# Attention over hyperedges: VectorE's operations of one row block interleaved with those of its neighbours

**Profiler page.** How to read it: one execution, slowest core, us unless ns; L and a number is a source line. 1 busy time by engine, 2 the same in 40 slices (tenths; PEclk the granted TensorE clock), 3 DMA queues, 4 the chain that set the end, 5 groups by cost and what they waited for, 6 DMA issues and landing times. The chain is left out here.

```text
span 3746.7 us, 95006 instructions
## 1 busy us (share of the span) xinstructions
PE 3193.1 (85%) x24282; PEld 2884.5 (77%) x24282; DVE 2374.5 (63%) x6785; ACT 1813.1 (48%) x4465; POOL 1413.8 (38%) x1422
## 2 busy tenths in 40 slices
PE   0617999959887999999799999969999993598887
PEld 0315777738674999999599999959999993597766
DVE  4766888852436666666666666656666666896553
ACT  1224555526304666666466666636666662574000
POOL 0001222200003777776277777727777771000000
PEclk9557898869997999999899999989999997798989
DMA  1004666628443777777377777727777771320434
GB/s 28 1 2 138 211 211 209 210 100 292 178 156 106 214 214 213 214 214 206 96 214 214 214 214 214 214 84 213 214 214 214 214 214 29 101 94 27 176 130 152
DMA packets 468805, 615.53 MB, mean 164 GB/s; under 512 B 53572, under 2 KB 408319, under 8 KB 468603
## 3 DMA queue, kind: packets, MB, share of 16 engines
q1 hardware_dynamic: 403704, 426.06, 36.8%
q0 software_dynamic: 61280, 167.27, 16.6%
q10 hardware_dynamic: 3744, 21.28, 1.4%
HBM read 510.26 MB, written 104.16 MB: 164 GB/s over the span
## 5 line engine op out<-in xcount | busy, mean ns | idle before, releaser
L1669 POOL DMA_INDIRECT l_msg_got<-send_rows,l_msg_idx x1272 | 1261.3, 992 | 545.8 <-issue 488.2
L1810 ACT ACTIVATE l_msg_hid_t<-l_msg_ps,l_b 128x256 f32<-128x256 f32 x1254 | 527.1, 471 | 632.1 <-PE l_msg_ps L1760 632.1
L1769 PE MATMUL l_msg_ps<-l_w,l_msg_hid_t 128*128 128x128 f32 x4992 | 657.8, 274 | 0.0
L1769 PEld LDWEIGHTS l_msg_ps<-l_w,l_msg_hid_t 128*128 128x128 f32 x4992 | 610.5, 191 | 0.0
L1754 PE MATMUL l_msg_ps<-l_msg_edge,l_we_h 128*128 128x256 f32 x2508 | 603.7, 303 | 0.0
L1710 DVE TENSOR_TENSOR l_agg<-l_agg,l_msg_ps_a 125x256 f32 x627 | 263.9, 421 | 308.7 <-issue 308.1
L1697 DVE TENSOR_TENSOR l_msg_msg_b<-l_msg_ps,l_b 128x256 f32<-128x256 f32 x624 | 264.9, 425 | 300.6 <-PE l_msg_ps L1769 298.8
L1214 PE MATMUL l_spread_ps<-l_spread_parts,l_spread_at 125*125 125x384 bf16 x2500 | 430.3, 331 | 28.4 <-DMA l_spread_at<-a_cols 23.7
L1754 PEld LDWEIGHTS l_msg_ps<-l_msg_edge,l_we_h 128*128 128x128 f32 x2508 | 433.5, 191 | 0.0
L1214 PEld LDWEIGHTS l_spread_ps<-l_spread_parts,l_spread_at 125*125 125x125 bf16 x2500 | 341.3, 139 | 95.2 <-DMA l_spread_at<-a_cols 24.3
L1748 PE MATMUL l_msg_ps<-ident,l_msg_got 128*128 128x128 f32 x2508 | 379.7, 274 | 36.6 <-DMA l_msg_got<-send_rows,l_msg_idx 36.6
(11 more groups left out here) (330 smaller groups left out, 4850.0 us busy)
## 6 DMA issues: line engine op xcount, KB each, us to landing
l_msg_edge<-edges SPq DMA_DIRECT2D x636, 256.0 KB
l_spread_at<-a_cols SPq DMA_DIRECT2D x75, 800.0 KB, 4.3
edges<-encode_both SPq DMA_DIRECT2D x100, 500.0 KB, 6.4
l_msg_rel_b<-rel_rows SPq DMA_DIRECT2D x636, 64.0 KB
encode_raw<-in_edge_attr SPq DMA_DIRECT2D x100, 250.0 KB
l_msg_got<-send_rows,l_msg_idx POOLq DMA_INDIRECT x1272
a_cols<-l_spread_at ACTq DMA_DIRECT2D x25, 800.0 KB
l_spread_a<-a_rows SPq DMA_DIRECT2D x25, 782.0 KB
```

The costliest lines, as they stand in the source:

```text
L1669: pool.indirect_dma_start(got[m][:, h, :], None, p_dram, bass.IndirectOffsetOnAxis(ap=idx[m][:, h:h + 1], axis=0)).then_inc(gathered[m], 16)
L1769: ins = nc.tensor.matmul(ps2[q][:, h, 0:D], hid_t[q][:, c, h * 128:(h + 1) * 128], M.w2[:, c, :], start=(c == 0), stop=(c == 1))
L1810: ins = nc.scalar.activation(hid_t[q][:, c, :], ps1[q][:, c, :], ACT.Relu, bias=M.b1[:, c:c + 1])
```

**Starting point.**

| what | value |
|---|---|
| time before, median of 3 runs | 3748.01 us (3745.70 to 3754.14) |
| the profiled execution's own time | 3748.45 us |
| its span in the profile | 3746.7 us |
| granted TensorE clock, mean of the span | 0.913 |
| first membership to last addition to x in the attention | 3205.22 to 3444.59 us |
| 3297 to 3333 us (36 us within the attention): TensorE busy | 33.68 us |
| same stretch: VectorE busy | 33.63 us |
| same stretch: ScalarE busy | 25.12 us |
| same stretch: DMA share, granted clock | 0.26, 1.00 |

**Task.**

```python
def _L2_gnn_ref(node_feats, hyperedge_index, num_hyperedges, W):
    node_idx = hyperedge_index[0]
    he_idx = hyperedge_index[1]
    gathered = node_feats[node_idx]
    scores = jnp.einsum('ed,d->e', gathered, W[0])
    seg_max = jax.ops.segment_max(scores, he_idx, num_segments=num_hyperedges)
    seg_max = jnp.where(jnp.isfinite(seg_max), seg_max, 0.0)
    w = jnp.exp(scores - seg_max[he_idx])
    denom = jax.ops.segment_sum(w, he_idx, num_segments=num_hyperedges)
    w_norm = w / jnp.maximum(denom, 1e-20)[he_idx]
    out = jax.ops.segment_sum(w_norm[:, None] * gathered, he_idx, num_segments=num_hyperedges)
    return out
...
    h = jnp.maximum(_layernorm(x, axis=-1), 0.0)
    x = x + _L2_gnn_ref(h, edge_index, 3125, L2_gnn_W)
```

**Modification.** On VectorE, `take_max` and `add` are split into smaller stages, and the list of the pipeline has seven stages in place of three. Membership is found two rows ahead of the weighting in place of one, in two buffers in place of one. The bounding of a denominator is placed between the maximum of one row and its negation, the inversion between the weighting and the addition, each for another row. The operations, their number and their shapes are the same.

```diff
-        member = p.sb("member", [R, N], BF16)
+        member = [p.sb(f"member{b}", [R, N], BF16) for b in two]
...
+            def find_members(c, m, n):
+                at_least(dve, a_in[m], n * 16 + 16)
+                at_least(dve, maxed, c - 1)
+                nc.vector.tensor_scalar(member[m % 2][:, :], a_sb[m][0:R, 0:N], 1.0, None, ALU.min).then_inc(membered, 1)
+
             def take_max(c, m, n):
                 b = m % 2
-                at_least(dve, a_in[m], n * 16 + 16)
-                nc.vector.tensor_scalar(member[:, :], a_sb[m][0:R, 0:N], 1.0, None, ALU.min).then_inc(membered, 1)
                 at_least(dve, membered, c + 1)
                 at_least(dve, turned, c * NB - 3 * NB)
                 dve.sem_inc(begun, 1)
-                nc.vector.tensor_tensor_reduce(out=masked[m][:, :], in0=member[:, :], in1=srel[:, :], scale=1.0, scalar=0.0,
+                nc.vector.tensor_tensor_reduce(out=masked[m][:, :], in0=member[b][:, :], in1=srel[:, :], scale=1.0, scalar=0.0,
                                                op0=ALU.mult, op1=ALU.max, accum_out=top[b][:, 0:1]).then_inc(maxed, 1)
+
+            def negate(c, m, n):
+                b = m % 2
                 at_least(dve, maxed, c + 1)
+                at_least(dve, exped, c - 1)
                 nc.vector.tensor_scalar(ntop[b][:, :], top[b][:, :], -1.0, None, ALU.mult).then_inc(topped, 1)
...
-            def add(c, m, n):
-                b, w = m % 2, c.value
+            def bound(c, m, n):
                 at_least(dve, weighted, c + 1)
                 nc.vector.tensor_scalar(den[m][:, :], den[m][:, :], 1e-20, None, ALU.max).then_inc(bounded, 1)
+
+            def invert(c, m, n):
                 at_least(dve, bounded, c + 1)
                 at_least(dve, done, c - 3)
                 nc.vector.reciprocal(rden[m][:, :], den[m][:, :]).then_inc(inverted, 1)
+
+            def add(c, m, n):
+                b, w = m % 2, c.value
                 at_least(dve, inverted, c + 1)
                 at_least(dve, product, c + 1)
                 nc.vector.scalar_tensor_tensor(out=at(K.x, w), in0=ps_o[b][0:R, 0:D], scalar=rden[m][:, 0:1], in1=at(K.x, w),
                                                op0=ALU.mult, op1=ALU.add).then_inc(done, 1)
-            pipeline(dve, W, [(1, take_max), (0, weigh), (-2, add)])
+            pipeline(dve, W, [(2, find_members), (1, take_max), (-1, bound), (1, negate), (0, weigh), (-1, invert), (-2, add)])
```

More of the change, by code:

```diff
@@ L1899, in take_max @@
                 dve.sem_inc(begun, 1)
-                nc.vector.tensor_tensor_reduce(out=masked[m][:, :], in0=member[:, :], in1=srel[:, :], scale=1.0, scalar=0.0,
+                nc.vector.tensor_tensor_reduce(out=masked[m][:, :], in0=member[b][:, :], in1=srel[:, :], scale=1.0, scalar=0.0,
                                                op0=ALU.mult, op1=ALU.max, accum_out=top[b][:, 0:1]).then_inc(maxed, 1)
+            def negate(c, m, n):
+                b = m % 2
                 at_least(dve, maxed, c + 1)
+                at_least(dve, exped, c - 1)
                 nc.vector.tensor_scalar(ntop[b][:, :], top[b][:, :], -1.0, None, ALU.mult).then_inc(topped, 1)
             def weigh(c, m, n):
-                b = m % 2
                 at_least(dve, exped, c + 1)
```

**Effect.** The kernel needs nearly the same time, 0.25% less.

The changed kernel takes 3739.59 us, the median of 14 runs (3730.99 to 3747.23); the kernel before, timed beside it, 3747.55 us (14 runs, 3742.30 to 3760.26). The ratio is 0.9975, with a 95% interval of 0.9965 to 0.9985: faster by 9.4 us, or 5.6 to 13.1 (the two medians differ by 7.96 us). The spans of the two profiled executions differ by 12.3 us (3746.7 and 3734.4), but 4.8 us of that lie ahead of the attention (its first membership starts at 3205.22 and at 3200.42), in code that is the same in both. The attention itself, from the first membership to the end of the last addition, shrank from 239.37 to 230.81 us, by 8.56 us.

What follows compares the result with a forecast made beforehand. VectorE sets the attention's pace, then TensorE at about 8.3 us a row: 0.65 us on some 22 rows is 14.3, less 0.8, so 13.5 us gained. Predicted 3734.5 us, range 3730 to 3741.

Steps and rivals of the forecast that it cites:

- What VectorE saves, forecast as 0.35 and 0.47 us a row, less 0.05: VectorE's attention row: 0.35 us saved from membership to maximum, 0.47 from bounding to next membership, 0.05 lost delaying the negation.
- TensorE then takes over, at 8.3 us a row: Attention stage: with VectorE's row at about 8.2 us, TensorE's row of 8.29 us sets the pace, gaining 0.65 a row.
- The rows outside the loop and the start, taken off as 0.8 us: Attention: 0.8 us off the gain for a third membership ahead of the first weighting and shorter gaps outside the loop.
- The way to the other side, computed waits ahead of seven pieces: VectorE: computed waits cost about 0.3 us at four more places, 1.2 us a row, some 3757 us; chance of slower 0.02.

**Why the prediction was right, and where its sum was off.**

**The main cause.** The kernel got faster, by 9.4 us (ratio 0.9975, 0.9965 to 0.9985), because VectorE, which set the pace of the attention (TensorE started each row of the loop 0.13 to 0.15 us after the end of VectorE's weighting), no longer waits for its own last result between dependent operations. A row of the loop went from 8.98 to 8.45 us; 16 rows of that are 8.5 us, and the whole stage shrank by 8.56 us. Membership found two rows ahead, as the only change, already brought the row to 8.59 us and the stage down by 8.05 us (ratio 0.9971); the splitting of the short operations alone brought 8.65 us and 4.62 us (ratio 0.9984). The two parts don't add up in the row (0.39 and 0.33 us alone, 0.53 together), because beyond them another limit sets it. The forecast was 3734.5 us and a gain of 13.5 us; the measured 3739.59 us lies in the forecast range, 1.4 us below its upper end. The cause was right, and the gain was put too high by two steps that are named below.

**What VectorE saves, forecast as 0.35 and 0.47 us a row, less 0.05.** Right in the sum: 0.76 us measured, 0.77 forecast. Membership to maximum went from 1.25 to 0.88 us, a saving of 0.37. Bounding to the next membership took 0.84 us; what is left of it behind the weighting, inversion and addition, takes 0.45, a saving of 0.39, and the bounding delays the negation by nothing that can be seen: it starts 0.12 us after the maximum's readout began, as before. A row without a foreign wait took 8.18 us, where 8.2 was forecast.

The page "VectorE: DVE Perf Modes" of the Trainium skill, section "The DRAIN you can't avoid", reports eight copies that took 13.88 us whether each or only the last signalled a semaphore, so that the semaphore costs nothing extra. In this case every operation signals before and after the change; what cost time is an operation's wait for the one right ahead of it. Membership and maximum took 1.25 us with that wait between them and 0.88 us with the wait met long before. For such a dependent neighbour the measurement decides: the wait is not free.

**"TensorE then takes over, at 8.3 us a row".** This is the step that failed. TensorE alone does need 8.2 to 8.3 us, but the row was 8.45 us. The larger of two engines' rows is what a pipeline reaches only if each can run ahead of the other. Here VectorE's last operation of a row, the addition, stood in line before the next membership and waited for a product that TensorE had just finished, while TensorE waited for the weighting that VectorE could only do after that addition: 8.07 us on VectorE, 0.14 us to hand over, 8.28 us on TensorE and 0.38 us back are 16.87 us for two rows, 8.44 a row. With the addition moved half a row later, behind the maximum of the next row, and nothing else touched, both waits vanished, TensorE ran without a gap, the row fell to 8.19 us and the stage by another 4.47 us (ratio to the kernel before 0.9957, 0.9944 to 0.9969). This is the 8.3 us that the sum assumed, and a little better. The forecast gain of 13.5 us is thus near that of the order with the later addition (13.03 us in the trace), not of this one. That these two agree so closely is partly luck: with the later addition the loop gained more than forecast (16 rows at 0.79 us), and the start and the rows outside the loop far less, as TensorE's first row with products took 11.03 us there.

**The rows outside the loop and the start, taken off as 0.8 us.** Too little. The sum gave 0.65 us to each of 22 rows, six of them outside the loop, and took 0.8 us off, so that these rows and the start stood at some 3.1 us of net gain; in the profile they gave none. The first rows took 8.68 to 8.69 us before, not 8.95, so less could be saved there: the eight distances between additions outside the loop shrank by 1.73 us in all. The weighting that feeds TensorE's first row with products ended 20.85 us after the first membership, as before (20.81 us), so that the third membership put in ahead of it cost what the saved waits gave. But this row of TensorE then took 9.95 us (3221.34 to 3231.29) and not 8.29 us, since its first products ran at the lower clock; the 1.66 us ate what the other rows outside the loop gained. That is one profiled execution of each kernel; whether the other executions lost the same is not known.

**The way to the other side, computed waits ahead of seven pieces.** The rival was that a wait with a computed value costs 0.3 us at each of four more places and makes the kernel slower. It did not come. The idle time before bounding, negation and inversion is 0.0 to 0.1 us over all 25 rows. A wait that is met while a long operation runs costs nothing that can be seen.

**What to carry to other kernels.**

Where an engine runs in order and its next operation needs the one just issued, an independent operation of a neighbouring row between the two takes the wait off, and the trace shows the gain ahead of time: here 1.25 us from start to start of an operation that takes 0.97 us. When the two busiest engines come close to each other, add up the closed circuits too, handovers included, and not only each engine's row: an operation that waits for the other engine's last result belongs where the line can spare the wait, here behind the next long operation and not ahead of it.

**What the runs showed of the hardware.**

TensorE's clock differed at the same point of the same start. In all five profiles TensorE had been idle for some 41 us, did the first row's 25 transposes, idled for 2.1 to 3.2 us, and began its first row with products. The stretches (us; busy time and instructions of each engine; granted clock, DMA share, GB/s) around that point are, for the kernel before,

```profile
3218.00:3226.00 8.00, 5.61 (x25) 5.32 (x25) 7.78 (x9) 5.37 (x8) 0.00 (x0) 0.61 0.30 100
3226.00:3234.00 8.00, 7.91 (x72) 7.91 (x73) 7.78 (x9) 4.40 (x7) 0.00 (x0) 1.00 0.30 100
```

and for the changed kernel

```profile
3213.60:3221.00 7.40, 5.40 (x25) 5.21 (x25) 7.40 (x6) 4.95 (x8) 0.00 (x0) 0.66 0.33 108
3221.30:3226.00 4.70, 4.66 (x27) 4.66 (x28) 4.70 (x7) 2.21 (x3) 0.00 (x0) 0.64 0.49 170
3226.00:3231.00 5.00, 5.00 (x48) 5.00 (x48) 3.15 (x3) 2.31 (x4) 0.00 (x0) 1.00 0.14 26
```

In the kernel before that row ran at a granted clock of 1.00 (2.4 GHz) from its start; in the changed kernel the first 4.7 us of it had 0.64, a mix of the two levels, and TensorE got through 27 instructions in them and through 48 in the next 5.0 us. With membership ahead alone the row ran at 1.00, with the short operations split alone and with the later addition partly at the lower level. The row began 7.73 us after the first transpose with membership ahead alone and 7.74 us after it in the changed kernel, so that distance does not decide it.

The traces do show a difference ahead of it. In the kernel before and with membership ahead alone, all 25 transposes ran at 0.50 (5.61 us); the clock rose in the idle time behind them and stayed. In the other three it rose while the transposes still ran (they took 5.40, 5.51 and 4.50 us), and it fell to 0.50 again: in the changed kernel it was 1.00 from 3219.0 to 3221.5, of which TensorE worked 0.16 us, and 0.50 from 3222.2 to 3225.0. In all three the fall came in the idle time or within the first microsecond of the row behind it. So the row ran at the higher level where the rise came after the last transpose, and partly at the lower one where it came before. Five profiles go together in this way, but no run was made to test it, and why the rise came sooner in some is left open.
